# The local part of a score shift moved ahead of the last class attention, and a cast divided at another column

## The chip, the cores and the metric

The kernel runs on 1 core of one Trainium2 chip. The metric is the device time of one execution in microseconds; the median of several runs is given, and beside it the time of the one execution that the hardware profiler recorded.

## What is computed

A block of attention and a small feed-forward layer on x of 8 x 512 x 128 (batch, tokens, width), all in float32. The attention has 16 heads of 64 and a fixed mask: a token sees its own segment of 64 tokens and, beyond it, the tokens at a distance that is a multiple of 4, up to 256.

```python
def ref(x):
    h = layernorm(x)
    q, k, v = (h @ w).reshape(B, S, 16, 64) for w in (w_q, w_k, w_v)
    scores = einsum('bqhd,bkhd->bhqk', q, k) / 8 + mask
    out = einsum('bhqk,bkhd->bqhd', softmax(scores), v).reshape(B, S, 1024) @ w_o
    x = x + layernorm(out)
    f = layernorm(x) @ W.T + b + layernorm(x) @ (up_aux @ (lora_up @ (lora_down @ down_aux))).T
    return x + layernorm(f)
```

## The kernel before

One unit of attention work is two heads (h = 0, 1) of one batch; 8 batches with 8 such groups make 64 units. The kernel is a software pipeline over them, written out by hand: in step s each engine runs a fixed list of stages, each on a unit of its own, found by a lag. LAG_Y = 5 is the projection of a unit, LAG_S = 6 its scores, LAG_SHIFT = 7 the subtraction of the maximum, one step later p_hi and p_lo, LAG_PV = 9 the product with the values and the output projection. A batch's residual, norms and feed-forward layer (the tail) follow from LAG_TAIL = 10 on, over several steps. A step number modulo 8 says what it holds beside this: in one of eight steps TensorE transposes a new x ("new" in the code), in one of eight it does the tail's feed-forward layer ("tail"), and the other six are ordinary.

**Order of the work.** Each engine runs its own queue in the order written, with semaphore waits between the engines. Nothing is reordered, so a wait holds all that stands behind it on its engine.

**Scores.** Keys of one residue class modulo 4 ("class", 4 matmuls of 256 columns, the whole 128x128 array) and the keys of the own segment ("local", pairs of matmuls with 64 output rows each, in two column tiles of the array) are separate parts. A score buffer has 1536 columns: 0 to 1023 class, 1024 to 1535 local (CLS = 1024, SC = 1536). There are two score buffers, used in turn. The queries come in two float16 parts, y_hi and y_lo; scores from y_hi alone (`scores_begin`, `scores_middle`, `scores_end`, lines 468 to 482) give a maximum, which VectorE finds and which goes into one row of y_lo by DMA. The y_lo part, with that shift in it, is added one step later by `shift_class` (line 484) and `shift_local` (line 489).

**Softmax and product.** ScalarE takes exp of the whole score buffer into p32 (line 719), which waits for the semaphore `shifted` of `shift_local`. One step later it casts p32 to p_hi in two instructions (lines 697 and 704), and GpSimd forms p_lo = p32 - p_hi (line 398). TensorE then multiplies with the values: `attend_class` (line 496, 12 matmuls a head, whole array) and `attend_local` (line 506, 24 pairs in all in two turns, in two row tiles of 64). Head 0 collects in bank work[0], head 1 in work[1]. ScalarE copies the two banks to z_sb (line 714) and `output` (line 523) multiplies them with vo (line 526) back into work. VectorE (lines 791 to 802) and ScalarE (line 733) with GpSimd (line 404) scale and add them up over the heads.

**The step on TensorE** (line 537): the mask matmul into the score buffer (line 473), which waits for `exp_ready` of the exp that last read this buffer, that of the step before; class scores; the projection of head 0 (lines 449 to 451), or a transposition; further scores; the projection of head 1; the attention of an older unit. In ordinary steps the attention part runs class attention of head 0, local attention turn 0, `shift_class`, local attention turn 1, class attention of head 1, `shift_local`, output of head 0 and of head 1. In the new and the tail steps both shift parts stand together behind the class attention.

**The step on ScalarE** (line 671): y copy of one head (line 692), first part of the p_hi cast (line 697), y copy of the other head, y_hi cast (line 702), second part of the p_hi cast (line 704), in new steps xC_hi (line 708), the two z copies, the exp, and the scaling of head 1's output (line 733). In ordinary steps the first z copy waits for `z_first_done` (end of local attention) and the second for `z_done` (end of class attention); in the others both wait for `z_done`. `attend_local` turn 0 waits for both y copies, since the projections and the products share the banks work[0] and work[1].

The waits around the exp:

```python
wait_step(pe, exp_ready, p, 1, -1)                                                # L470, ahead of the mask matmul
wait_step(act, z_first_done if h == 0 and not turned_first else z_done, pv, 1, 1) # L712, ahead of a z copy
wait_step(act, shifted, pm, 1, 1)                                                 # L717, ahead of the exp
```

Of the kernel before, what the change touches and what calls it, by code (L numbers as in the profile page):

```python
# [25 lines left out]
ACT = mybir.ActivationFunctionType  # L26
# [47 lines left out]
def wait(eng, sem, pos, per_pair, inner):  # L74

    v = pos.count(per_pair, inner)
    if not isinstance(v, int):

        assert per_pair * (1 + pos.k) + inner > 0
    elif v <= 0:  # L80
        return
    eng.wait_ge(sem, v)


def wait_step(eng, sem, pos, each, more):

    wait(eng, sem, pos, each * PAIR, each * pos.s + more)
# [7 lines left out]
def dilated_attention_lora_block(nc, x, w_q, w_k, w_v, w_o, ffn_w, ffn_b, lora_down, lora_up, down_aux, up_aux, out):  # L95
# [6 lines left out]
    CLS = DIL * HG * P  # L102
    LOC = HG * NP * SEG
    SC = CLS + LOC
    NBLK = SC // 32
    TOTAL = B * GROUPS
# [3 lines left out]
    with ExitStack() as ctx:  # L110
        def sb(name, shape, dt=F32):
            return ctx.enter_context(nc.sbuf_tensor(name, shape, dt))
# [4 lines left out]
        def sem(name):  # L117
            return ctx.enter_context(nc.semaphore(name))
# [66 lines left out]
        p32 = [sb(f"p32{i}", [P, SC]) for i in range(2)]  # L185
        p_hi = [sb(f"p_hi{i}", [P, SC], F16) for i in range(4)]
# [58 lines left out]
        p_hi_ready = sem("p_hi_ready")  # L245
# [196 lines left out]
        def _(pe):  # L442
# [41 lines left out]
            def shift_class(p):  # L484

                wait(pe, shift_placed[p.s % 2], p, 16 * (PAIR // 2), 16 * (p.s // 2 + 1))
                class_scores(p, xC_hi, y_lo, True)
# [8 lines left out]
            def attend_class(p, h, first):  # L496
                for n, (xv, pr) in enumerate(parts):
                    for r in range(DIL):
                        col = (r // 2 * HG + h) * 2 * P
                        last = pe.matmul(z[h][:, r, :].rearrange("d (g i) -> d g i", i=SI), xv[p.par][:, r, :],  # L500
                                         pr[p.s % 4][:, col:col + 2 * P].rearrange("k (g r i) -> k g r i", r=2, i=SI)[:, :, r % 2, :],
                                         start=h == first and n == 0 and r == 0, stop=h != first and n == 2 and r == DIL - 1, skip_group_check=True)
                if h != first:
                    last.then_inc(z_done, 1)

            def attend_local(p, turn, first):

                if turn == 1:

                    wait_step(pe, z_half_done, p, 1, 1)  # L510
                for n, (xv, pr) in enumerate(parts):
                    for pair in range(NP):
                        for h in range(HG):
                            half = (turn + h) % 2
                            at, sg = half * SEG, 2 * pair + half
                            col = CLS + (h * NP + pair) * SEG
                            last = pe.matmul(z[h][:, :, sg * SI:(sg + 1) * SI], xv[p.par][at:at + SEG, DIL + pair, :],  # L517
                                             pr[p.s % 4][at:at + SEG, col:col + SEG],
                                             start=h != first and turn == 0 and n == 0 and pair == 0, stop=h == first and turn == 1 and n == 2 and pair == NP - 1,
                                             skip_group_check=True)  # L520
                last.then_inc(z_first_done if turn else z_half_done, 1)
# [15 lines left out]
            def step(i, s):  # L537
                py, ps, pm, pv = (Pos(i, s, lag) for lag in (LAG_Y, LAG_S, LAG_SHIFT, LAG_PV))
                prev = Pos(i, s, LAG_PV + 1)
                p, pf = Pos(i, s, 0), Pos(i, s, LAG_TAIL + 5)  # L540
                new = p.g == G_XT and p.valid(TOTAL)
                tail = pf.g == GROUPS - 1 and pf.valid(TOTAL)
                if ps.valid(TOTAL):
                    if isinstance(i, int) and PAIR * i + s == LAG_S:

                        pe.wait_ge(dve_setup, 7)
                    scores_begin(ps)
                if new or tail:

                    if new or prev.valid(TOTAL):  # L550
                        bank_free(py, prev, 0)
                if new:

                    wait_batch(pe, xn_ready, p, 1, 1)
                    for r in range(DIL):
                        last = pe.transpose(work[0][:, r * P:(r + 1) * P], xn[:, DIL + r, :], ident[:])
                    last.then_inc(xT_done, 1)
                elif tail:

                    wait_batch(pe, hid_ready, pf, 1, 1)  # L560
                    for r in range(DIL):
                        last = pe.transpose(work[0][:, r * P:(r + 1) * P], hid[:, r, :], ident[:])
                    last.then_inc(hidT_done, 1)
                if py.valid(TOTAL) and py.g == 0:

                    wait_batch(pe, xC_ready, py, 2, 2)
                if py.valid(TOTAL) and not (new or tail):
                    bank_free(py, prev, 0)
                    project(py, 0)
                if ps.valid(TOTAL):  # L570
                    scores_middle(ps)
                if tail:

                    wait_batch(pe, hidT_ready, pf, 1, 1)
                    for r in range(DIL):
                        last = pe.matmul(work[0][:, r * P:(r + 1) * P], hidT[:, r, :], weffT[:], start=True, stop=True)  # L576
                    last.then_inc(ffn_done, 1)
                if ps.valid(TOTAL):
                    scores_end(ps)
                if py.valid(TOTAL):  # L580
                    bank_free(py, prev, 1)
                    project(py, 1)
                if new:

                    wait_batch(pe, xT_lo_ready, p, 1, 1)
                if tail:

                    wait_batch(pe, ffn_ready, pf, 1, 1)
                if py.valid(TOTAL) and (new or tail):
                    project(py, 0)  # L590
                if pv.valid(TOTAL):

                    wait_step(pe, p_ready, pv, 1, 1)
                    wait_batch(pe, xv_ready, pv, 1, 1)
                    first = 1 if new or tail else 0
                    for n, h in enumerate((first, 1 - first)):

                        if py.valid(TOTAL):
                            wait_step(pe, y_copied, py, HG, n + 1)
                        else:  # L600
                            bank_free(py, prev, h)
                        if n == 0:
                            attend_class(pv, h, first)
                    attend_local(pv, 0, first)
                if pm.valid(TOTAL) and not (new or tail):
                    shift_class(pm)
                if pv.valid(TOTAL):
                    attend_local(pv, 1, first)
                    attend_class(pv, 1 - first, first)
                if pm.valid(TOTAL):  # L610
                    if new or tail:
                        shift_class(pm)
                    shift_local(pm)
                if pv.valid(TOTAL):
                    for h in range(HG):

                        wait_step(pe, z_ready, pv, HG, h + 1)
                        output(pv, h)
# [51 lines left out]
        def _(act):  # L670
            def step(i, s):
                py, pm, ph, pv = (Pos(i, s, lag) for lag in (LAG_Y, LAG_SHIFT, LAG_SHIFT + 1, LAG_PV))
# [13 lines left out]
                for n in range(HG):  # L686
                    if py.valid(TOTAL):

                        h = 1 - n if turned_first else n
                        wait_step(act, y_done, py, HG, n + 1)  # L690
                        wait_step(act, y_lo_ready, py, 1, -1)
                        act.activation(y_sb[py.s % 2][:, h, :], work[h][:], ACT.Copy).then_inc(y_copied, 1)  # L692
                    if n == 0 and ph.valid(TOTAL):

                        wait_step(act, exp_ready, ph, 1, 1)
                        wait_step(act, z_done, ph, 1, -3)
                        act.activation(p_hi[ph.s % 4][:, CLS:SC], p32[ph.s % 2][:, CLS:SC], ACT.Copy).then_inc(p_hi_ready, 1)
                if py.valid(TOTAL):

                    wait_step(act, y_copied, py, HG, HG)  # L700
                    wait_step(act, shifted, py, 1, -3)
                    act.activation(y_hi[py.s % 4][:].rearrange("d h g r i -> d (h g r i)"), y_sb[py.s % 2][:].rearrange("d h n -> d (h n)"), ACT.Copy).then_inc(y_hi_ready, 1)  # L702
                if ph.valid(TOTAL):
                    act.activation(p_hi[ph.s % 4][:, 0:CLS], p32[ph.s % 2][:, 0:CLS], ACT.Copy).then_inc(p_hi_ready, 1)  # L704
                if p.g == G_XT and p.valid(TOTAL):

                    wait_batch(act, xT_hi_ready, p, 1, 1)
# [260 lines left out]
```

## Time and profile before

| | us |
|---|---|
| median of 3 runs | 675.09 |
| lowest, highest | 674.46, 678.23 |
| the profiled execution | 680.16 |
| its span, first to last instruction | 678.4 |
| mean granted TensorE clock, as a share of full speed | 0.949 |

The page gives the busy time of each engine over the span and, per group of instructions, how long the engine stood idle ahead of it and who ended that. A timeline lists instructions in order of time: start, duration (for merged rows from the first start to the last end), engine, line, operation, tiles written and read, count, and in brackets the idle time before it with the instruction that ended it. Matmuls overlap: the distance between two starts is what one costs in a stream, the duration contains the time through the array.

### The profile page before, as it was taken

Reading aid. Unit: us, or ns where it says so; the run is one execution under the profiler, and the core shown is the slowest. Engines: PE = TensorE matmul, PEld = TensorE weight load, DVE = VectorE, ACT = ScalarE, POOL = GpSimd, SP = SyncE. Lnnn points to the kernel's source line nnn. Section 1 sums busy time; section 2 is a strip of 40 time slices with the busy share of each in tenths; the row PEclk is TensorE's granted clock in tenths of the full one; section 3 lists DMA queues with packets and bytes.
Section 4 is the critical chain, followed back from the end, with each engine's and each line's share of the span. In section 5 each row is a group of like instructions: output and inputs, shape, how many; then the busy total and the mean of one; then the engine's idle time right before and its main releaser. Section 6 shows DMA issues by size and latency. Waiting matters only on the chain.

```text
span 678.4 us, 21653 instructions
## 1 busy us (share of the span) xinstructions
PE 607.2 (90%) x8677; PEld 458.7 (68%) x8677; DVE 539.4 (80%) x1587; ACT 487.4 (72%) x812; POOL 496.0 (73%) x296
## 2 busy tenths in 40 slices
PE   3776999999999999999999999999999999997831
PEld 1743677777777767776777777776777677775731
DVE  1447687789989988999889997998898998899243
ACT  2045688888878877887788797887788778885420
POOL 3033578888789888887789878987888778895452
PEclk9767899999999999999999999999999999999775
DMA  4000000001001100100001000100010000100000
GB/s 163 1 0 17 2 18 3 3 17 33 3 3 34 28 8 3 34 18 19 1 4 39 28 2 3 34 29 6 3 34 19 18 3 3 33 3 2 1 32 15
DMA packets 16248, 12.15 MB, mean 18 GB/s; under 512 B 4271, under 2 KB 13716, under 8 KB 16148
## 3 DMA queue, kind: packets, MB, share of 16 engines
q1 hardware_dynamic: 15680, 10.62, 5.3%
q8 instruction: 68, 1.11, 0.7%
q14 instruction: 32, 0.26, 0.1%
q10 hardware_dynamic: 468, 0.15, 0.1%
HBM read 6.44 MB, written 2.10 MB: 13 GB/s over the span
## 4 chain that ended last, share of the span: by engine, by line
PE 71%; DVE 13%; issue 7%; ACT 5%; POOL 2%; DMA 1%; ACTq 0%; POOLq 0%; DVEq 0%
PE work L526 15%; PE score L456 11%; PE work L500 10%; PE score L463 7%; PE work L517 7%; PE work L449 4%; PE score L473 3%; PE work L450 3%; PE work L451 3%; DVE blk_max L815 2%; DVE turned L810 2%; PE work L576 2%; DVE att L802 1%; ACT y_sb L692 1%; ACT p_hi L704 1%
## 5 line engine op out<-in xcount | busy, mean ns | idle before, releaser
L398 POOL TENSOR_TENSOR p_lo<-p,p_hi 128x1536 f16<-128x1536 f32 x64 | 199.0, 3109 | 1.0 <-ACT p_hi L704 0.9
L391 POOL TENSOR_TENSOR y_lo<-y_sb,y_hi 128x1024 f16<-128x1024 f32 x64 | 136.6, 2135 | 78.6 <-ACT y_hi L702 78.5
L526 PE MATMUL work<-vo,z_sb 128*128 128x128 f32 x1024 | 131.6, 282 | 2.9 <-ACT z_sb L714 2.9
L692 ACT ACTIVATE y_sb<-work 128x512 f32<-128x512 f32 x128 | 76.3, 596 | 74.0 <-PE work L451 71.3
L810 DVE STREAM_TRANSPOSE turned<-score 128x1536 f32<-128x1536 f32 x64 | 112.9, 1765 | 20.3 <-PE score L463 20.0
L526 PEld LDWEIGHTS work<-vo,z_sb 128*128 128x128 f32 x1024 | 119.5, 192 | 9.4 <-ACT z_sb L714 4.4
L815 DVE TENSOR_REDUCE blk_max<-turned 128x48 f32<-128x1536 f32 x64 | 112.2, 1753 | 2.2
L719 ACT ACTIVATE p<-score,g_max 128x1536 f32<-128x1536 f32 x64 | 98.6, 1541 | 1.1 <-PE score L463 1.1
L733 ACT ACTIVATE u_sb<-work,rden 128x128 f32<-128x128 f32 x224 | 63.8, 368 | 42.8 <-DVE rden L798 42.8
L404 POOL TENSOR_TENSOR att_odd<-att_odd,u_sb 128x512 f32<-128x512 f32 x56 | 74.8, 1336 | 22.8 <-ACT u_sb L733 22.8
L714 ACT ACTIVATE z_sb<-work 128x512 f32<-128x512 f32 x128 | 68.6, 583 | 11.2 <-PE work L500 6.9
L702 ACT ACTIVATE y_hi<-y_sb 128x1024 f16<-128x1024 f32 x64 | 67.7, 1057 | 2.0
L802 DVE SCALAR_TENSOR_TENSOR att<-work,rden,att 128x128 f32<-128x128 f32 x224 | 66.5, 339 | 2.0
L704 ACT ACTIVATE p_hi<-p 128x1024 f16<-128x1024 f32 x64 | 66.7, 1042 | 0.0
L823 DVE TENSOR_REDUCE quad_max<-blk_max 32x48 f32<-32x48 f32 x256 | 49.1, 192 | 8.1
L500 PE MATMUL work<-p_hi,xv_hi 128*128 128x128 f16 x512 | 50.8, 222 | 5.0 <-POOL p_lo L398 1.8
L449 PE MATMUL work<-xC_hi,g_hi 128*128 128x512 f16 x128 | 50.8, 397 | 1.2 <-DVE g_lo L935 1.2
L500 PEld LDWEIGHTS work<-p_hi,xv_hi 128*128 128x128 f16 x512 | 33.3, 98 | 26.4 <-issue 8.9
L450 PE MATMUL work<-xC_hi,g_lo 128*128 128x512 f16 x128 | 50.3, 393 | 0.0
L500 PE MATMUL work<-p_lo,xv_hi 128*128 128x128 f16 x512 | 50.2, 221 | 0.0
L500 PE MATMUL work<-p_hi,xv_lo 128*128 128x128 f16 x512 | 50.2, 221 | 0.0
L451 PE MATMUL work<-xC_lo,g_hi 128*128 128x512 f16 x128 | 49.9, 390 | 0.0
(138 smaller groups left out, 1141.9 us busy)
## 6 DMA issues: line engine op xcount, KB each, us to landing
x_in<-_attn_hidden_states_dram SPq DMA_DIRECT2D x8, 256.0 KB, 3.1
xn<-xn SPq DMA_DIRECT2D x32, 64.0 KB, 2.2
x_res<-_attn_hidden_states_dram SPq DMA_DIRECT2D x8, 256.0 KB, 2.8
out_dram<-x_out SPq DMA_DIRECT2D x8, 256.0 KB, 2.1
y_lo<-shift SPq DMA_DIRECT2D x64, 2.0 KB, 1.7
wq_sb<-in_L_attn_w_q_dram SPq DMA_DIRECT2D x1, 512.0 KB, 4.8
wk_sb<-in_L_attn_w_k_dram SPq DMA_DIRECT2D x1, 512.0 KB, 5.7
wv_sb<-in_L_attn_w_v_dram SPq DMA_DIRECT2D x1, 512.0 KB, 6.9
```

Of the source, the lines that this page charges most:

```text
L391: pool.tensor_tensor(y_lo[p.s % 4][:].rearrange("d h g r i -> d (h g r i)"), y_sb[p.s % 2][:].rearrange("d h n -> d (h n)"), y_hi[p.s % 4] ...
L398: pool.tensor_tensor(p_lo[p.s % 4][:], p32[p.s % 2][:], p_hi[p.s % 4][:], ALU.subtract).then_inc(p_ready, 1)
L404: pool.tensor_tensor(att_odd[p.par][:], att_odd[p.par][:], u_sb[p.s % 2][:], ALU.add).then_inc(added_odd, 1)
L449: pe.matmul(work[h][:], g_hi[:, head, :], xh, start=True, stop=False)
L456: pe.matmul(half[:, :, r % 2, :], xC[p.par][:, r, :], y[p.s % 4][:, :, :, r, :].rearrange("d h g i -> d (h g) i"), start=False, stop=end a ...
L500: last = pe.matmul(z[h][:, r, :].rearrange("d (g i) -> d g i", i=SI), xv[p.par][:, r, :], pr[p.s % 4][:, col:col + 2 * P].rearrange("k (g ...
L526: last = pe.matmul(work[h][:, r * P:(r + 1) * P], z_sb[p.s % 2][h][:, r * P:(r + 1) * P], vo[:, h * PAIRS_W + p.g, :], start=True, stop=True)
L692: act.activation(y_sb[py.s % 2][:, h, :], work[h][:], ACT.Copy).then_inc(y_copied, 1)
L704: act.activation(p_hi[ph.s % 4][:, 0:CLS], p32[ph.s % 2][:, 0:CLS], ACT.Copy).then_inc(p_hi_ready, 1)
L719: act.activation(p32[pm.s % 2][:], score[pm.s % 2][:], ACT.Exp, scale=exp_scale).then_inc(exp_ready, 1)
L810: dve.transpose(turned[:], score[p.s % 2][:]).then_inc(turned_ready, 1)
L815: dve.tensor_reduce(blk_max[:], turned[:].rearrange("q (b k) -> q b k", k=32), AX_X, ALU.max).then_inc(blk_max_ready, 1)
```

## The change

It has two parts. In ordinary steps TensorE issues `shift_local` directly behind `attend_local` turn 1 and ahead of `attend_class` of head 1; the new and tail steps keep their order. ScalarE's two casts to p_hi are divided at column 512 instead of column 1024: the first now takes columns 512 to 1535 (1024 of them), the second 0 to 511. The whole diff:

```diff
@@ tensor, step @@
                 if pv.valid(TOTAL):
                     attend_local(pv, 1, first)
+                if pm.valid(TOTAL) and not (new or tail):
+                    shift_local(pm)
+                if pv.valid(TOTAL):
                     attend_class(pv, 1 - first, first)
-                if pm.valid(TOTAL):
-                    if new or tail:
-                        shift_class(pm)
+                if pm.valid(TOTAL) and (new or tail):
+                    shift_class(pm)
                     shift_local(pm)
@@ scalar, step @@
-                        act.activation(p_hi[ph.s % 4][:, CLS:SC], p32[ph.s % 2][:, CLS:SC], ACT.Copy).then_inc(p_hi_ready, 1)
+                        act.activation(p_hi[ph.s % 4][:, 512:SC], p32[ph.s % 2][:, 512:SC], ACT.Copy).then_inc(p_hi_ready, 1)
...
-                    act.activation(p_hi[ph.s % 4][:, 0:CLS], p32[ph.s % 2][:, 0:CLS], ACT.Copy).then_inc(p_hi_ready, 1)
+                    act.activation(p_hi[ph.s % 4][:, 0:512], p32[ph.s % 2][:, 0:512], ACT.Copy).then_inc(p_hi_ready, 1)
```

## Rows read from the trace of the kernel before

**Rows 1.** The page: its first line, and TensorE's busy time.

```profile
span 678.4 us, 21653 instructions
...
PE 607.2 (90%) x8677; PEld 458.7 (68%) x8677; DVE 539.4 (80%) x1587; ACT 487.4 (72%) x812; POOL 496.0 (73%) x296
```

**Rows 2.** Windows: length, busy PE, PEld, DVE, ACT, POOL, clock, DMA.

```profile
235.00:310.00 75.00, 73.05 (x1131) 55.31 (x1130) 67.21 (x200) 61.76 (x103) 62.52 (x36) 1.00 0.07 18
```

**Rows 3.** Timeline of TensorE in one ordinary step.

```profile
286.99 0.59 PE L473 MATMUL score<-mask,ident_b 128*128 128x512 bf16 x2
...
292.58 0.40 PE L500 MATMUL work<-p_hi,xv_hi 128*128 128x128 f16 x4
292.81 0.39 PE L500 MATMUL work<-p_hi,xv_lo 128*128 128x128 f16 x4
293.03 0.39 PE L500 MATMUL work<-p_lo,xv_hi 128*128 128x128 f16 x4
293.35 0.41 PE L463 MATMUL score<-y_lo,xT_hi 128*64 128x128 f16 x8
293.69 2.05 PE L526 MATMUL work<-vo,z_sb 128*128 128x128 f32 x16
295.58 0.59 PE L473 MATMUL score<-mask,ident_b 128*128 128x512 bf16 x2
```

**Rows 4.** Timeline of ScalarE in the same step.

```profile
289.20 0.62 ACT L697 ACTIVATE p_hi<-p 128x512 f16<-128x512 f32 x1
290.47 0.60 ACT L692 ACTIVATE y_sb<-work 128x512 f32<-128x512 f32 x1 [0.64 <-PE work L451]
291.10 1.06 ACT L702 ACTIVATE y_hi<-y_sb 128x1024 f16<-128x1024 f32 x1
292.06 1.04 ACT L704 ACTIVATE p_hi<-p 128x1024 f16<-128x1024 f32 x1
293.01 1.06 ACT L714 ACTIVATE z_sb<-work 128x512 f32<-128x512 f32 x2
293.96 1.54 ACT L719 ACTIVATE p<-score,g_max 128x1536 f32<-128x1536 f32 x1
```

**Rows 5.** Timeline of a tail step, ScalarE and then TensorE.

```profile
337.34 0.62 ACT L697 ACTIVATE p_hi<-p 128x512 f16<-128x512 f32 x1
337.86 0.59 ACT L692 ACTIVATE y_sb<-work 128x512 f32<-128x512 f32 x1
...
340.43 1.08 ACT L714 ACTIVATE z_sb<-work 128x512 f32<-128x512 f32 x2
341.40 1.55 ACT L719 ACTIVATE p<-score,g_max 128x1536 f32<-128x1536 f32 x1
...
340.01 0.39 PE L500 MATMUL work<-p_lo,xv_hi 128*128 128x128 f16 x4
...
343.00 0.39 PE L473 MATMUL score<-mask,ident_b 128*128 128x512 bf16 x1
```

**Rows 6.** Timeline near the end, where ScalarE has little to do.

```profile
619.01 0.39 PE L500 MATMUL work<-p_lo,xv_hi 128*128 128x128 f16 x4
...
619.43 0.60 ACT L714 ACTIVATE z_sb<-work 128x512 f32<-128x512 f32 x1 [0.17 <-PE work L500]
```

**Rows 7.** Waits, whole span: who waited for whom, total us, times, longest.

```profile
PE work L556 <- DVE att L802: 5.0, 6, 0.8
```

**Rows 8.** Timeline of VectorE ahead of a transposing step: first and last of 17.

```profile
303.48 0.18 DVE L791 RECIPROCAL rden<-work 128x4 f32<-128x4 f32 x1 [0.38 <-PE work L526]
...
314.26 0.32 DVE L802 SCALAR_TENSOR_TENSOR att<-work,rden,att 128x128 f32<-128x128 f32 x1
```

**Rows 9.** Timeline of a transposing step, ScalarE and then TensorE.

```profile
320.63 0.66 ACT L708 ACTIVATE xC_hi<-xT_hi 128x512 f16<-128x512 f16 x1
321.20 1.05 ACT L714 ACTIVATE z_sb<-work 128x512 f32<-128x512 f32 x2
...
320.24 0.39 PE L500 MATMUL work<-p_lo,xv_hi 128*128 128x128 f16 x4
```

## The prediction

> **What bounds the kernel now.** The page first: TensorE is busy for 607.2 of 678.4 us [rows 1], so most of what TensorE is asked to do is on the path. The table of windows next: in a 75 us stretch of the middle TensorE is busy for 73.05 us at a granted clock of 1.00, the 2.4 GHz level [rows 2]. So the clock is no term here, and only about 2 us in 75 are waits. The question is whether ScalarE is far behind or just behind, and that only the timeline of one ordinary step shows.
>
> An ordinary step runs from one mask matmul to the next, 286.99 to 295.58: 8.59 us [rows 3]. Near its end TensorE does the second local attention, the last class attention from 292.58, the local shift from 293.35, and the output projection from 293.69, and the next step's mask matmul starts at 295.58. ScalarE beside it [rows 4] casts p_hi at 292.06, copies the two z halves in one go from 293.01 to 294.07, and takes exp from 293.96 to 295.50. The next mask matmul writes the very score buffer that this exp reads, and waits for it. It starts 0.08 us after the exp's end; where TensorE does wait for an exp, in the tail step, the distance is 0.05 (341.40 + 1.55 = 342.95, then 343.00) [rows 5]. So in an ordinary step the exp is **only 0.03 us from being the bound**. ScalarE itself has no idle time from 290.47 to that end. Two chains of equal length run side by side, and a step costs more as soon as either grows.
>
> **The change, part by part.** Ordinary steps (neither a transposing step nor a tail step) with attention and a next step's scores: 60 steps between LAG_PV and the last score, less 7 that transpose x and 6 that transpose the tail, so 47.
>
> *Moving the local shift.* No instruction is added or removed, no DMA, and no queue but TensorE's is touched. From its start to the next work the local shift takes 293.69 - 293.35 = 0.34 us [rows 3]. Within it, and ahead of it, lies a change of tile shape: a group of four class attention matmuls takes 293.03 - 292.81 = 0.22 us to the next group, the last such group 293.35 - 293.03 = 0.32 us to the local shift, so such a change is worth 0.10 us. Before, the sequence after the second local attention has three (rows tile to full, full to column tile, column tile to full); afterwards two (row tile to column tile, column tile to full). TensorE alone gains 0.10 us a step. The change from row tile to column tile is not in this trace. Below, it costs nothing (0.10 less); above, it counts as two changes (0.10 more); I take one, since every change seen costs about that.
>
> The Trainium skill, page "TensorEngine Tiling (Array Packing)", section Key Properties, says that changing the tiling mode drains TensorE where changing only the tile does not. The 0.10 us agrees with it; by that rule alone the change would be a gain, which is the first rival below.
>
> What the class attention's end releases decides against it. ScalarE's order is z copy 0, z copy 1, exp. The exp waits for the local shift, which now ends earlier, but z copy 1 stands in front of it and waits for the class attention, which now **ends 0.34 us later**. How tight this is: in the last step with little ScalarE work the class attention ends at 619.01 + 0.39 = 619.40 and the copy that waits for it starts at 619.43 and takes 0.60 [rows 6]. In the ordinary step the class attention ends at 293.03 + 0.39 = 293.42; with the same 0.03 and 0.60 the copy would end at 294.05 and is seen to end at 294.07 [rows 3, 4]. Slack 0.02. So the exp starts 0.34 - 0.02 = 0.32 us later, uses up the 0.03 in front of the mask matmul, and the next step starts 0.34 - 0.05 = **0.29 us later**. TensorE's gain of 0.10 is lost in that wait. Everything behind the mask matmul in TensorE's queue (scores, projections, both attentions) moves with it, and so do ScalarE's y copies, so the loop closes once a step. 47 x 0.29 = 13.6 us. Bounds: 0.19 and 0.39 a step.
>
> *What absorbs a part.* In 6 steps TensorE waits for VectorE's att before it transposes x, 5.0 us in all, 5.0 / 6 = 0.83 each [rows 7]. VectorE gets there late: from its wait for the output projection at 303.48 to the last att at 314.26 it has no idle in 17 rows, because normalising x and a_ln falls into that stretch [rows 8]. This chain hangs on the output projection two steps back, not on the mask matmuls between. So the delays of those two ordinary steps, 2 x 0.29 = 0.58, end inside the 0.83 us: 12 of the 47 cost nothing, -3.5 us. The output projection that starts the chain comes 0.10 us earlier in its step: 6 x 0.10 = -0.6 us.
>
> *The casts of p_hi.* The sum over the two parts stays. The first part grows from 512 to 1024 columns: a 1024 column cast takes 0.96 us to the next instruction (291.10 to 292.06) where the 512 column one takes 0.52 (337.34 to 337.86) [rows 4, 5], 0.44 more in front of the second y copy and 0.44 less behind it. In ordinary steps the second y copy stands idle for 0.64 us until its projection [rows 4]; that wait hides the 0.44, and were it gone the 0.44 would be paid in each step. Behind it z copy 0 may start 0.3 us or so earlier; nobody waits for that, as z copy 1 is late next. In the 6 tail steps no idle time stands before the second y copy [rows 5], so the local attention behind it starts 0.44 us later, and with it the end of the class attention (340.01 + 0.39 = 340.40), for which the z copies at 340.43 wait already [rows 5]. Cost 6 x 0.44 = +2.6 us. In the 7 transposing steps the same 0.44 is covered by the cast of xC_hi: the class attention ends at 320.24 + 0.39 = 320.63, would end at 321.07, and the z copies start at 321.20 behind that cast [rows 9]. Nothing, but with only 0.10 us to spare; without the cover up to 7 x 0.44.
>
> *Sum.* 13.6 - 3.5 - 0.6 + 2.6 = **+12.1 us**. The profiled execution took 680.16 us (span 678.4), 5 us over the median of the runs, so the sum predicts 692.3 for such an execution and 675.09 + 12.1 = 687.2 for the median. VectorE and GpSimd are given nothing more to do and get longer steps; p_lo on GpSimd waits for y_hi, not for the casts.
>
> **The rivals.**
> 1. *Faster: the tile change is saved and the exp does not hold.* 47 x 0.10 = 4.7 us less: 670.4. For it: TensorE is the busiest engine [rows 1]. It decides only if the exp can come 0.34 us later without the mask matmul noticing; the rows give it 0.05. Chance 0.06. (The drain rule quoted above from the Trainium skill's page "TensorEngine Tiling (Array Packing)" would make it come out so if TensorE alone counted.)
> 2. *No change: the delay is absorbed elsewhere.* All 47 steps would need a wait such as that of [rows 7]. In ordinary steps the other wait of TensorE is that of the local attention for the second y copy, and this copy moves with the step's own scores, so it gives nothing back. 675. Chance 0.07.
> 3. *Slower, but nothing absorbed.* If VectorE's late chain moves with the mask matmuls after all, 13.6 + 2.6 = 16.2 us: 691.3. Chance 0.15.
> 4. *The longer first cast holds the y copy in every step.* It would need more than the 0.31 us that is left (289.20 + 0.96 = 290.16 against 290.47): 47 x 0.44 on top, 708. Chance 0.02.
> My forecast has 0.70. That the order does not take hold (the exp starts no earlier than before although the local shift ended) is not a rival but what I forecast.
>
> **How the numbers follow.** Likeliest 687.2. Bounds: with 0.19 a step and nothing in the tail steps 35 x 0.19 - 0.6 = 6.1, 681; with 0.39, nothing absorbed, 47 x 0.39 + 2.6 = 20.9, 696. Range 681 to 696, which leaves out rivals 1, 2 and 4. A measurement of this kernel can tell about 0.5%, 3.4 us, from no change: faster 0.06, same 0.07, slower 0.87.
>
> **What the profile would show.** Right: mask matmuls that wait for the exp in nearly all ordinary steps, 0.2 to 0.4 us each and 10 to 15 us in all; ordinary steps of 8.9 us instead of 8.59; z copy 1 apart from copy 0 and waiting for the class attention; tail steps 0.4 us longer; the wait for att before the transposes down to about 0.2 us. Wrong: ordinary steps of 8.5 us (rival 1); steps longer and the wait for att still at 0.83 (rival 3); no idle time before the second y copy (rival 4). If the local shift behind the local attention starts much more than 0.12 us after the last of it, the tile change was mis-sized.

## The result and the profile after

The changed kernel takes 688.10 us, the median of 6 runs (685.56 to 690.01), and the kernel before 676.66 us beside it (6 runs, 674.02 to 679.00): a ratio of 1.0173 with a 95% interval of 1.0143 to 1.0204. The profiled execution took 689.83 us where that of before took 680.16. Its page, first line and busy times:

```profile
span 688.1 us, 21653 instructions
...
PE 605.5 (88%) x8677; PEld 455.8 (66%) x8677; DVE 543.9 (79%) x1587; ACT 499.5 (73%) x812; POOL 495.2 (72%) x296
```

The same instructions as in [rows 1], TensorE busy for 1.7 us less, and yet a span 9.7 us longer: TensorE stands idle more. (The 1.7 us are no gain of the change: ahead of step 10 TensorE was busy for 49.68 us instead of 52.56, which the section on the first steps takes up, and from there to step 68 for 515.37 instead of 513.94.) For whom, the view of the waits says (who waited for whom; us in all, times, longest):

```profile
ACT z_sb L716 <- PE work L500: 33.8, 56, 6.0
...
PE score L473 <- ACT p L721: 16.2, 49, 1.6
...
PE work L556 <- DVE att L804: 1.1, 6, 0.2
```

TensorE now waits 49 times for the exp, 16.2 us in all. Two of these waits, 1.64 us each, stand in the first steps, where the kernel before has two as well (5.0 us); the other 47 are new, 0.27 or 0.28 us each, 13 us together. The z copies wait 56 times for the class attention. And the wait of [rows 7] for VectorE's att has gone from 5.0 us to 1.1. One ordinary step on TensorE, from one mask matmul to the next, answers to [rows 3]:

```profile
289.17 0.60 PE L473 MATMUL score<-mask,ident_b 128*128 128x512 bf16 x2 [0.28 <-ACT p L721]
...
294.44 0.28 PE L517 MATMUL work<-p_hi,xv_lo 64*128 64x64 f16 x8
294.55 0.28 PE L517 MATMUL work<-p_lo,xv_hi 64*128 64x64 f16 x8
294.76 0.41 PE L463 MATMUL score<-y_lo,xT_hi 128*64 128x128 f16 x8
295.11 0.40 PE L500 MATMUL work<-p_hi,xv_hi 128*128 128x128 f16 x4
...
295.57 0.39 PE L500 MATMUL work<-p_lo,xv_hi 128*128 128x128 f16 x4
295.79 2.01 PE L526 MATMUL work<-vo,z_sb 128*128 128x128 f32 x16
298.07 0.39 PE L473 MATMUL score<-mask,ident_b 128*128 128x512 bf16 x1 [0.28 <-ACT p L721]
```

And ScalarE beside it, which answers to [rows 4]:

```profile
291.39 1.05 ACT L699 ACTIVATE p_hi<-p 128x1024 f16<-128x1024 f32 x1
292.66 0.60 ACT L694 ACTIVATE y_sb<-work 128x512 f32<-128x512 f32 x1 [0.21 <-PE work L451]
...
294.25 0.61 ACT L706 ACTIVATE p_hi<-p 128x512 f16<-128x512 f32 x1
294.88 0.60 ACT L716 ACTIVATE z_sb<-work 128x512 f32<-128x512 f32 x1
295.99 0.60 ACT L716 ACTIVATE z_sb<-work 128x512 f32<-128x512 f32 x1 [0.52 <-PE work L500]
296.48 1.54 ACT L721 ACTIVATE p<-score,g_max 128x1536 f32<-128x1536 f32 x1
```

The step is 8.90 us long, from 289.17 to 298.07, where it was 8.59. Follow its end backwards. The mask matmul at 298.07 waits for the exp, which ends at 296.48 + 1.54 = 298.02. The exp stands behind z copy 1, which is now apart from copy 0 and has waited 0.52 us for the class attention. That ends at 295.57 + 0.39 = 295.96, and the copy starts at 295.99. The local shift ended at 294.76 + 0.41 = 295.17, 1.3 us before the exp began, and nobody profits.

The tail step answers to [rows 5], ScalarE first:

```profile
340.09 1.05 ACT L699 ACTIVATE p_hi<-p 128x1024 f16<-128x1024 f32 x1
341.04 0.59 ACT L694 ACTIVATE y_sb<-work 128x512 f32<-128x512 f32 x1
...
343.61 1.08 ACT L716 ACTIVATE z_sb<-work 128x512 f32<-128x512 f32 x2 [0.37 <-PE work L500]
```

```profile
341.68 0.29 PE L517 MATMUL work<-p_hi,xv_hi 64*128 64x64 f16 x8 [0.52 <-ACT y_sb L694]
...
343.19 0.39 PE L500 MATMUL work<-p_lo,xv_hi 128*128 128x128 f16 x4
...
346.18 0.60 PE L473 MATMUL score<-mask,ident_b 128*128 128x512 bf16 x2
```

From the first cast to the second y copy it is now 0.95 us (340.09 to 341.04) where it was 0.52. TensorE's local attention waits 0.52 us for that copy, and ScalarE then waits 0.37 us for the class attention. The tail step is 11.07 us long, against 10.66.

In the step that transposes x, TensorE's wait is what has shrunk:

```profile
315.88 0.61 PE L473 MATMUL score<-mask,ident_b 128*128 128x512 bf16 x2 [0.27 <-ACT p L721]
...
317.11 0.66 PE L556 MATMUL work<-ident,xn 128*128 128x128 f32 x4 [0.18 <-DVE att L804]
...
323.15 0.39 PE L500 MATMUL work<-p_lo,xv_hi 128*128 128x128 f16 x4
...
326.21 0.61 PE L473 MATMUL score<-mask,ident_b 128*128 128x512 bf16 x2
```

The wait for att is 0.18 us, and the step takes 10.33 us (315.88 to 326.21), where that kind of step took 10.97 before.

### The profile page after: what moved, and what is told of

It reads as the page before. It is cut to its first block, busy times and chain, and to the rows that moved or that the text cites. A ratio compares the mean times of both kernels' runs of the same rounds, so it can differ in the third digit from the quotient of the medians.

```text
span 688.1 us, 21653 instructions
## 1 busy us (share of the span) xinstructions
PE 605.5 (88%) x8677; PEld 455.8 (66%) x8677; DVE 543.9 (79%) x1587; ACT 499.5 (73%) x812; POOL 495.2 (72%) x296
## 3 DMA queue, kind: packets, MB, share of 16 engines
q8 instruction: 68, 1.11, 0.7%
## 4 chain that ended last, share of the span: by engine, by line
PE 63%; DVE 14%; ACT 11%; issue 8%; POOL 2%; DMA 1%; ACTq 0%; POOLq 0%; DVEq 0%
PE score L456 11%; PE work L500 11%; PE work L517 8%; ACT p L721 8%; PE score L463 8%; PE work L526 5%; PE score L473 4%; PE work L449 4%; PE work L451 3%; PE work L450 3%; DVE blk_max L817 2%; DVE turned L812 2%; DVE xn L883 2%; PE work L576 2%; DVE att L804 1%
## 5 line engine op out<-in xcount | busy, mean ns | idle before, releaser
L526 PE MATMUL work<-vo,z_sb 128*128 128x128 f32 x1024 | 129.6, 280 | 0.1
L716 ACT ACTIVATE z_sb<-work 128x512 f32<-128x512 f32 x128 | 74.8, 595 | 38.8 <-PE work L500 33.8
L473 PE MATMUL score<-mask,ident_b 128*128 128x512 bf16 x128 | 39.2, 388 | 19.9 <-ACT p L721 16.2
```

Of the source, the lines that this page charges most:

```text
L526: last = pe.matmul(work[h][:, r * P:(r + 1) * P], z_sb[p.s % 2][h][:, r * P:(r + 1) * P], vo[:, h * PAIRS_W + p.g, :], start=True, stop=True)
L716: act.activation(z_sb[pv.s % 2][h][:], work[h][:], ACT.Copy).then_inc(z_ready, 1)
```

## The experiments

The lengths below are read as above, from mask matmul to mask matmul. From the start of step 10, when the pipeline is full, to the start of step 68 there are 58 steps: 45 ordinary ones, 6 that transpose x, 6 tail steps and step 12, a transposing step with no att to wait for.

| kernel | ordinary | tail | transposing | start of step 10 | steps 10 to 68 | ratio to before, 95% |
|---|---|---|---|---|---|---|
| before | 8.59 | 10.66 | 10.97 | 79.10 | 526.44 | |
| before, again | 8.59 | 10.66 | 10.99 | 79.52 | 526.51 | |
| after | 8.90 | 11.07 | 10.34 | 76.19 | 538.98 | 1.0173 (1.0143 to 1.0204) |
| after, again | 8.90 | 11.07 | 10.34 | 76.63 | 538.95 | one run, 687.87 us |
| e1, the move alone | 8.90 | 10.64 | 10.34 | 73.94 | 536.31 | 1.0103 (1.0065 to 1.0141) |
| e2, the cast alone | 8.59 | 11.09 | 10.97 | 75.08 | 528.97 | 0.9994 (0.9966 to 1.0021) |
| e3, the move in 12 steps | 8.59, the 12: 8.90 | 10.66 | 10.35 | 79.25 | 526.31 | 1.0010 (0.9974 to 1.0046) |
| e5, shift ahead of the second local attention | 8.90 | 11.07 | 10.36 | 77.27 | 539.05 | one run, 689.35 us |
| e4, exp in two parts | 8.47, 1 of 8: 8.69 | 10.78 | 11.20 | 73.47 | 525.01 | 0.9943 (0.9914 to 0.9973) |
| e6, as e4, att first in 3 of 8 steps | 8.47, seven of 8.63 to 9.86 | 10.64 | 10.32 | 71.33 | 521.68 | 0.9856 (0.9825 to 0.9888) |
| e7, as e4, att first in 2 of 8 steps | 8.47, 1 of 8: 8.68 | 10.64 | 10.31 | 75.19 | 518.35 | 0.9836 (0.9805 to 0.9868) |
| e8, the change in the first steps alone | 8.59 | 10.66 | 10.99 | 77.63 | 527.11 | 1.0013 (0.9995 to 1.0032) |

### The two parts apart

e1 is the changed kernel with the two casts divided at column 1024 again (its diff against the changed kernel stands below); e2 is the kernel before with the casts divided at column 512, the same two lines the other way round.

```diff
-act.activation(p_hi[ph.s % 4][:, 512:SC], p32[ph.s % 2][:, 512:SC], ACT.Copy).then_inc(p_hi_ready, 1)
+act.activation(p_hi[ph.s % 4][:, CLS:SC], p32[ph.s % 2][:, CLS:SC], ACT.Copy).then_inc(p_hi_ready, 1)
...
-act.activation(p_hi[ph.s % 4][:, 0:512], p32[ph.s % 2][:, 0:512], ACT.Copy).then_inc(p_hi_ready, 1)
+act.activation(p_hi[ph.s % 4][:, 0:CLS], p32[ph.s % 2][:, 0:CLS], ACT.Copy).then_inc(p_hi_ready, 1)
```

> The local shift is moved as in the change, the casts of p_hi are divided at 1024 as before. Theory (the exp comes late because z copy 1 waits for a class attention that ends 0.34 us later): ordinary steps stay at 8.90 us, as with the whole change; tail steps go back to 10.66 us from 11.07; transposing steps still give back 0.6 us each. Total about 35 x 0.31 = +10.8 us over the kernel before, ratio 1.016, some 2.5 us under the whole change. Rival (the longer first cast is the cause): ordinary steps back at 8.59 us, ratio 1.000.

> Only the casts of p_hi are divided at 512; TensorE's order is that of before. Theory: ordinary steps 8.59 us as before (the time that ScalarE wins behind the casts lies in front of z copy 1, which waits for the class attention anyway), tail steps 11.07 us, transposing steps unchanged: 6 x 0.41 = +2.5 us, ratio 1.004. Rival (ScalarE is the bound of the ordinary step, and the shorter second cast lets the exp start 0.4 us earlier): ordinary steps under 8.5 us and ratio under 0.998. Rival (the longer first cast holds the y copy in every step): ordinary steps 9.0 us, ratio 1.03.

The two parts act on different kinds of steps, and do not overlap. The move alone gives the ordinary steps their 8.90 us and the transposing ones their 10.34; the cast alone gives the tail steps their 0.43 (10.66 to 11.09) and leaves the ordinary ones at 8.59. Over steps 10 to 68 that is 536.31 - 526.44 = +9.9 us and +2.5 us, together 12.4 of the changed kernel's +12.5. The ordinary step of e2 on ScalarE tells something that [rows 4] could not:

```profile
288.87 0.61 ACT L704 ACTIVATE p_hi<-p 128x512 f16<-128x512 f32 x1
289.50 0.60 ACT L714 ACTIVATE z_sb<-work 128x512 f32<-128x512 f32 x1
290.27 0.60 ACT L714 ACTIVATE z_sb<-work 128x512 f32<-128x512 f32 x1 [0.18 <-PE work L500]
290.76 1.53 ACT L719 ACTIVATE p<-score,g_max 128x1536 f32<-128x1536 f32 x1
```

With the second cast short, z copy 0 is out early and copy 1 is seen to wait 0.18 us for the class attention; the step is 8.59 us as before. The exp starts 6.95 us into the step here (283.81 to 290.76) and 6.97 in the kernel before. So in the old order too the class attention's end all but set the start of z copy 1 and of the exp; ScalarE was busy up to 0.02 us behind that moment, which hid the wait.

Both totals missed, on the low side: e1's ratio is 1.0103 where 1.016 stood, and e2's 0.9994 where 1.004 stood. The steps are nearer: +2.5 us in e2 as expected, +9.9 in e1, a little under the 10.8 that stood there. The profiled executions of both were through the first steps earlier, with step 10 at 73.94 and 75.08 us instead of 79.10. That is taken up in the section on the first steps.

### What the transposing steps absorb

e3 moves the local shift only in the two ordinary steps of each batch that the theory called free, and leaves the casts at column 1024.

```diff
+early = 16 <= PAIR * i + s <= 60 and s % GROUPS in (2, 3)
...
-if pm.valid(TOTAL) and not (new or tail):
+if pm.valid(TOTAL) and early:
     shift_local(pm)
 if pv.valid(TOTAL):
     attend_class(pv, 1 - first, first)
+if pm.valid(TOTAL) and not early and not (new or tail):
+    shift_local(pm)
```

> Casts as before; the local shift is moved only in the 12 ordinary steps that stand directly ahead of the six transposing steps which wait for VectorE's att. Theory (their delay ends inside that wait): these 12 steps take 8.90 us each, the six transposing steps 10.34 us instead of 10.97, total 12 x 0.31 - 6 x 0.64 = -0.1 us, ratio 1.000. Rival (VectorE's chain moves with the mask matmuls, and the shorter transposing steps of the whole change come from something else): 12 x 0.31 = +3.7 us, ratio 1.0055, transposing steps still 10.97 us.

TensorE around one such pair, the second of the two steps and the transposing one behind it:

```profile
304.59 0.60 PE L473 MATMUL score<-mask,ident_b 128*128 128x512 bf16 x2 [0.20 <-ACT p L723]
...
313.49 0.60 PE L473 MATMUL score<-mask,ident_b 128*128 128x512 bf16 x2 [0.19 <-ACT p L723]
314.73 0.66 PE L556 MATMUL work<-ident,xn 128*128 128x128 f32 x4 [0.20 <-DVE att L806]
...
323.84 0.60 PE L473 MATMUL score<-mask,ident_b 128*128 128x512 bf16 x2
```

The 12 steps do take 8.90 us (304.59 to 313.49), and the transposing step behind them 10.35 instead of 10.97. Steps 10 to 68 come to 526.31 us, as before. Twelve delays of 0.31 us are 3.7 us, and all of it is absorbed: VectorE's chain to att does not move with the mask matmuls between, and TensorE waits less for it.

### Does it matter when the local shift ends?

The theory says no: the exp is held by z copy 1, which is held by the class attention. e5 moves the local shift further ahead, in front of the second local attention.

```diff
+if pm.valid(TOTAL) and not (new or tail):
+    shift_local(pm)
 if pv.valid(TOTAL):
     attend_local(pv, 1, first)
-if pm.valid(TOTAL) and not (new or tail):
-    shift_local(pm)
```

> The changed kernel with the local shift one place earlier: directly behind the class shift, ahead of the second local attention. It no longer stands next to the class attention, but still in front of it. Theory (only the end of the class attention counts): the number of tile changes ahead of that end is the same, so the class attention ends as late as in the changed kernel, z copy 1 starts at 6.8 us of the step, ordinary steps 8.88 to 8.92 us. Rival (the direct neighbourhood of row tiles and column tiles is what costs): ordinary steps well under 8.9 us.

Two mask matmuls of e5, and the last class attention between them:

```profile
290.28 0.61 PE L473 MATMUL score<-mask,ident_b 128*128 128x512 bf16 x2 [0.15 <-ACT p L721]
...
296.67 0.39 PE L500 MATMUL work<-p_lo,xv_hi 128*128 128x128 f16 x4
...
299.18 0.61 PE L473 MATMUL score<-mask,ident_b 128*128 128x512 bf16 x2 [0.15 <-ACT p L721]
```

The step is 8.90 us again. The local shift is over earlier by a whole turn of local attention and the exp gains nothing, as the class attention ends where it did: 6.78 us into the step (296.67 + 0.39 - 290.28), against 6.79 in the changed kernel (295.96 - 289.17).

### Taking away what holds the exp

If z copy 1 in front of the exp is the cost, then a part of the exp put ahead of it should give the step back, and with it the tile change that TensorE saves. e4 divides the exp in the ordinary steps: the 512 local columns, ready after the local shift, go between the z copies, and only the 1024 class columns stay behind. The first cast is divided at 512 in ordinary steps and at 1024 in the others, which takes the cost off the tail steps.

```diff
+cut = CLS if turned_first else 512
...
+split = pm.valid(TOTAL) and pv.valid(TOTAL) and not turned_first
...
+                        if h == 0 and split:
+                            wait_step(act, shifted, pm, 1, 1)
+                            wait_step(act, p_ready, pm, 1, -1)
+                            exp(slice(CLS, SC))
...
+                    exp(slice(0, CLS if split else SC)).then_inc(exp_ready, 1)
```

> The local shift stays where the change puts it. In ordinary steps the exp is divided: its 512 local columns run between the two z copies, where ScalarE idles for the class attention, and the 1024 class columns behind z copy 1. The casts are divided at 512 in ordinary steps and at 1024 in the others. Theory (the loss is the exp's late end; TensorE itself saves a tile change): the class exp ends at about 7.30 + 1.05 = 8.35 us of the step, TensorE is done at 8.35 + 0.11, ordinary steps 8.46 to 8.50 us, so both kernels are beaten: 35 x -0.11 - 0.5 = about -4.5 us against the kernel before, ratio 0.993. Rival (the new place of the local shift costs TensorE time by itself, by a dear change between the two tile shapes): ordinary steps stay over 8.8 us, ratio over 1.01.

ScalarE at the end of an ordinary step of e4, and TensorE beside it:

```profile
277.57 0.60 ACT L722 ACTIVATE z_sb<-work 128x512 f32<-128x512 f32 x1
278.06 0.68 ACT L715 ACTIVATE p<-score,g_max 128x512 f32<-128x512 f32 x1
278.69 0.60 ACT L722 ACTIVATE z_sb<-work 128x512 f32<-128x512 f32 x1
279.18 1.11 ACT L715 ACTIVATE p<-score,g_max 128x1024 f32<-128x1024 f32 x1
```

```profile
278.26 0.39 PE L500 MATMUL work<-p_lo,xv_hi 128*128 128x128 f16 x4
278.49 2.01 PE L526 MATMUL work<-vo,z_sb 128*128 128x128 f32 x16
280.34 0.61 PE L473 MATMUL score<-mask,ident_b 128*128 128x512 bf16 x2
```

z copy 1 starts 0.04 us after the class attention's end (278.65), as before. But the exp behind it takes 1.11 us, and the mask matmul shows no idle time ahead of it. The ordinary step is 8.47 us: shorter than the 8.59 before the change. TensorE's gain from the change is real, and in the changed kernel it was lost in the wait for the exp. Still, the mask matmul starts 0.05 us after the exp's end, the distance at which the changed kernel waits for it (298.02 to 298.07). The two chains are again about equally long.

The ratio, 0.9943, is close to the 0.993 expected, but not by the reckoning behind it, which had -4.5 us in the steps; they are 525.01 - 526.44 = -1.4, and the rest lies outside them (step 10 starts at 73.47 us in the profiled execution). The step lengths say what became of the -4.5: 38 ordinary steps at -0.12 are -4.6 us, but six ordinary steps, one in eight, take 8.69 (+0.6), step 34 takes 8.82 and step 12 takes 10.17 instead of 9.95 (+0.2 each), the tail steps 10.78 (+0.7) and the transposing ones 11.20 (+1.4). That makes -1.5. The transposing steps are VectorE's doing, as the waits of e4 show; [rows 7] had 5.0 us in this place:

```profile
PE work L556 <- DVE att L815: 6.3, 6, 1.1
```

With TensorE faster by 0.12 us a step, VectorE's chain comes later still by comparison. e6 and e7 take on that: in some of the eight kinds of step VectorE finds the maxima behind the addition to att, not ahead of it. The diff is that of e7 against e4; e6 has (0, 3, 5) in its first line.

```diff
+late = s % GROUPS in (3, 5)
...
-maxima(ps)
+if not late:
+    maxima(ps)
...
+if late:
+    maxima(ps)
```

> The kernel with the divided exp, in which transposing steps, tail steps and those behind a batch's norms came out longer (11.20, 10.78 and 8.69 us), since VectorE is late there. In the ordinary steps in which VectorE starts late (step numbers 0, 3 and 5 modulo 8) it now adds up att ahead of the quad maxima instead of behind them; nothing else moves. Theory (TensorE waits for att there and nobody waits for the maxima yet): transposing steps about 10.5 us, the others 8.47 and 10.66 us, some 6 us less than with the divided exp alone, ratio to the kernel before 0.985 to 0.988. Rival (VectorE's sum of work sets the period, whatever the order): no gain, ratio 0.994.

> As the kernel with the divided exp and att ahead of the maxima, but only in steps 3 and 5 modulo 8; in steps 0 modulo 8 the maxima go first again, since with att first the shift row's DMA came late there (TensorE waited 4.7 us in all for it at the class shift). Theory: transposing steps stay at 10.32 us, tail steps at 10.64, the steps of up to 9.86 us are gone; the steps from 10 to 68 sum to 518 to 521 us (521.7 with 0, 3 and 5; 526.4 before). Rival: those long steps come from somewhere else and stay, 521.7 us or more.

In both the tail steps are back at 10.64 us and the transposing ones at 10.32 and 10.31. Over steps 10 to 68 e6 is 3.3 us shorter than e4, not the 6 expected, though its ratio of 0.9856 lies in the range named: it also has the earliest start of step 10, 71.33 us. In e6 the maxima are late for the shift, which goes into y_lo by DMA and for which TensorE then waits; e7, without the third kind of step, has little of that. The waits of e6, and those of e7:

```profile
PE score L456 <- DMA y_lo<-shift: 4.7, 5, 1.3
```

```profile
PE score L456 <- DMA y_lo<-shift: 1.8, 2, 1.5
```

e7 is faster than both kernels: 664.96 us (median), a ratio of 0.9836 (0.9805 to 0.9868) to the kernel before. Its steps 10 to 68 take 518.35 us, 8.1 less than before and within the 518 to 521 expected. One ordinary step in eight still takes 8.68 us, as in e4. In the one from 207.90 to 216.59 us the first projection starts 1.08 us into the step, where it is 0.88 two steps later, and VectorE's last addition to att, which reads the bank that the projection writes and for which it has to wait, ends at 1.02: the extra 0.21 us look like a wait for VectorE, too short to show as idle time. No experiment takes it away.

### The first steps

The profiled run of after starts step 10 at 76.19 us, that of before at 79.10; taken again it is 76.63 against 79.52. These 2.9 us belong to no step of the prediction. Steps 8 and 9 in windows (stretch, length, busy PE, PEld, DVE, ACT and POOL, granted clock, DMA share, GB/s), before and then after:

```profile
57.40:67.80 10.40, 7.03 (x45) 3.56 (x46) 6.10 (x17) 5.14 (x6) 2.37 (x2) 0.66 0.10 28
67.80:79.10 11.30, 11.28 (x132) 7.57 (x133) 6.32 (x18) 6.12 (x8) 7.41 (x5) 0.74 0.01 2
```

```profile
58.40:65.70 7.30, 4.42 (x45) 2.46 (x46) 5.47 (x14) 5.25 (x6) 2.31 (x2) 1.00 0.14 40
65.70:76.20 10.50, 10.20 (x133) 7.12 (x133) 7.51 (x26) 6.34 (x8) 8.04 (x6) 0.84 0.01 2
```

The same 45 records took 7.03 us of TensorE's time in one execution and 4.42 in the other: the granted clock was 0.66 in the one, a mixture of the 1.2 and the 2.4 GHz level (0.50 from 59 to 63 us, over 0.9 from 63 to 67), and 1.00, the 2.4 GHz level, in the other. While the pipeline fills, TensorE is far from always busy, in either case: 7.03 of 10.40 us before, 4.42 of 7.30 after. From step 10 to step 68 the granted clock is 1.00 in both. e8 asks whether the changed order of these first steps makes the difference: it applies the change up to step 11 and keeps the old order and casts behind.

```diff
+early = PAIR * i + s < 12 and not (new or tail)
...
+cut = 512 if PAIR * i + s < 12 else CLS
```

> The whole change, but in the steps before step 12 alone; from step 12 on everything is as before. Question: up to step 10 the kernel before took 79.1 and 79.5 us, the changed kernel 76.2 and 76.6. If that belongs to the change's own first steps, this kernel reaches step 10 at 76 to 77 us, takes 0.6 us more in steps 10 and 11 and comes out some 2 us under the kernel before, ratio 0.996 to 0.998. If it is a matter of the program as a whole or of chance, step 10 comes at 79 us or somewhere else.

```profile
57.50:67.40 9.90, 6.96 (x45) 3.56 (x45) 5.63 (x16) 5.14 (x6) 1.93 (x1) 0.67 0.11 29
67.40:77.60 10.20, 9.94 (x132) 6.91 (x132) 7.18 (x24) 6.34 (x8) 8.13 (x6) 0.87 0.01 2
```

The outcome that would have blamed the first steps of the change did not come; what came is covered by the other, which left the place open, and so says little. Step 10 starts at 77.63 us, between the two, step 8 has the low clock of before, step 9 a higher one, and the ratio is 1.0013 (0.9995 to 1.0032). e3, whose first steps are those of before, had 79.25; e1 and e2, with one part of the change each, had 73.94 and 75.08; e6 had 71.33. So the start of step 10 differs by up to 8 us between these executions, and neither the order of the first steps nor the casts alone explain it. Nor need it be the kernel at all: step 8 of the changed kernel took 7.28 us in one execution and 8.69 in the other, and the runs of before spread from 671.0 to 680.9 us, with its two profiled executions near the top of that.

The granted clock accounts for most of the size of these differences. As an estimate, take the span of each run times its mean granted clock. For before this is 643.8 us in the mean of the 29 runs taken beside e1 to e4, with a standard deviation of 1.0, although their times spread over 10 us (the seven at a clock of 0.949 took 680.0 to 680.9 us, the three at 0.959 took 671.0 to 671.8). For after it is 656.4, for e1 654.0, for e2 645.7. That is +12.5, +10.1 and +1.9 us, close to the +12.5, +9.9 and +2.5 from the steps, where the medians of e1 and e2 are only 8.7 and 0.6 us above that of before. e4 comes out at -2.3 against -1.4, and e6 agrees worst, with -7.0 against -4.8. So what the totals lack against the steps is, by this estimate, time at the lower clock outside steps 10 to 68. What decides how long the clock stays low in an execution remains open.

## Why the prediction held, and where it did not

687.2 us was predicted, in a range of 681 to 696, and 688.1 measured. By differences it is +12.1 against +11.4 us between the medians. Step by step:

- **The ordinary step.** Predicted +0.29 us, between 0.19 and 0.39; measured +0.31 (8.90). The mechanism is the one named: the mask matmul waits for the exp, the exp for z copy 1, the copy for the class attention, which ends later behind the local shift: 6.79 us into the step instead of 6.43, 0.36 us where 0.34 was predicted. The waits were to be 10 to 15 us in nearly all ordinary steps; they are 13 us in 47, leaving out the two of the first steps. One reading under this was not what the rows show: in the tail step of [rows 5] no idle time stands ahead of the mask matmul, and the only waits for the exp in the kernel before are those two of the first steps. The 0.05 us taken from it is right all the same, as the changed kernel shows where it does wait (298.02 to 298.07). e2 shows the chain without the change, e5 that the local shift's end does not count, and e4 that a shorter exp behind z copy 1 sets the step free. The first rival fails in the changed kernel for the reason given, and the 8.47 us step of e4 is what it would have looked like.
- **The change of tile.** Row tile to column tile was taken as one change of about 0.10 us. In the changed kernel the last groups of local attention follow one another at 0.11 us (294.44 to 294.55) and the local shift follows at 0.21 (294.76): one change of 0.10. From the start of the second local attention to the output projection TensorE now takes 1.48 us (294.31 to 295.79) where it took 1.57 (292.12 to 293.69), 0.09 of the 0.10 predicted. The sign named for a mis-sized change, a start much more than 0.12 us after the last of the attention, was badly set, as it left out the very 0.10 that the sum counts. That a change of the tiling mode drains TensorE (the Trainium skill, page "TensorEngine Tiling (Array Packing)", section Key Properties) agrees with these 0.10 us, between two small tiles as between a tile and the whole array.
- **What is absorbed.** Predicted -4.1 us, of it 3.5 for twelve delays and 0.6 for the earlier output projection; the six transposing steps are 0.63 us shorter, -3.8. The two delays of 0.31 us make up the 0.63 by themselves, so the term of 0.6 is not seen. In the kernel before the transposition starts 314.63 - 295.58 = 19.05 us after the mask matmul two steps ahead, in the changed one 317.11 - 298.07 = 19.04. VectorE's chain does start 0.13 us earlier, but takes 0.11 us longer. The row of before:

```profile
314.63 0.66 PE L556 MATMUL work<-ident,xn 128*128 128x128 f32 x4 [0.84 <-DVE att L802]
```

  e3 shows the absorbing alone. The third rival, nothing absorbed, is out, and so is the second, everything absorbed: the 33 steps that have no such wait behind them kept their delay. The wait for att was to fall to 0.2 us each and is 1.1 / 6.
- **The casts.** Predicted nothing in ordinary and transposing steps and +0.44 in a tail step; e2 gives 8.59 and 10.97 as before, and +0.43, in the changed kernel +0.41: 2.5 us for 2.6. In the transposing step shown, the class attention ends at 323.15 + 0.39 = 323.54, and the z copies behind the cast of xC_hi stay covered (ScalarE of that step):

```profile
323.10 0.66 ACT L710 ACTIVATE xC_hi<-xT_hi 128x512 f16<-128x512 f16 x1
323.67 1.05 ACT L716 ACTIVATE z_sb<-work 128x512 f32<-128x512 f32 x2
```

  The margin is as small as told: the copies start 323.67 - 323.54 = 0.13 us after that end, and a copy that waits for it starts after 0.03, which leaves 0.10. One remark beside the sum is wrong: p_lo on GpSimd does wait for both casts (line 396); y_hi is what y_lo ahead of it waits for. It cost nothing, as GpSimd stood idle for a cast once, for 0.9 us, in either kernel.
- **The fourth rival** would have shown as a second y copy without idle time. It still waits 0.21 us for its projection, where it waited 0.64.
- **What was missed.** Nothing in the prediction speaks of the first steps. Steps 10 to 68 are 12.5 us longer, the start is 2.9 us shorter, and the end is the same in this pair (72.9 us in both), which makes the 9.7 us between the two spans. "So the clock is no term here", concluded from [rows 2], holds for the middle of the kernel that those rows show, and not for its beginning, where the granted clock moved by more than a third. That the sum came within a microsecond of the median is in part luck: the base it was added to, 675.09, lies 1.6 us under the 676.66 measured beside the result, and the first steps took back a part of what the later ones cost. In e1 and e2, where the expectation was made in the same way, it missed the ratio.

## What to carry to other kernels

Moving work ahead of a join helps only if it is the last to arrive there: read first who ends each wait at the join, and an engine that is busy right up to that moment hides its wait, so compare the end of the producer with the start of the consumer. When two chains are equal within some hundredths of a microsecond, an edit must shorten both, and each gain makes a third chain the next to hold; e4 became worth its full price only after VectorE's order was changed too. Compare a kernel by the length of its steps as well as by its total, since the first steps can differ by microseconds between two executions of the same kernel.

## What the runs showed of the hardware

The granted clock of TensorE in the first steps differed between executions, 0.66 in before against 1.00 in after in step 8, and with it the busy time of 45 records by 2.6 us (7.03 against 4.42). Over all of a run it lay between 0.949 and 0.959 in 29 runs of one kernel, and their times moved with it, from 680.9 down to 671.0 us. A direct change from row tiles to column tiles cost TensorE 0.10 us, as much as one between either and the whole array. A ScalarE exp of 1536 columns (1.54 us) divided into 512 and 1024 took 0.68 and 1.11 us, 1.79 together; how much more of ScalarE's time that is, is not shown, as the copy behind the first part was held by the class attention anyway.
